# Attention with a routed expert layer: direct rows for head 0, earlier maxima, and the expert layers' end inside the loop

## The edit

Head 0's rows go straight from `parts` to `kM` and `qM`, by copies within SBUF on the SyncE and GpSimd queues; the store and load through DRAM begin with head 1. The low part is one DVE operation with two inputs, and PE's subtracting matmul (`take_part`) and the matrix `minus` are gone. Statistics of group 1 come ahead of the first normalisation, and its power is taken together with those of the weights' norms. Small operations of the masks move from DVE to POOL, and those left on DVE stand among the first five maxima tiles. On PE tile 0 comes before the third key projection, v1 to v3 and base(0); then PE takes two tiles, then two pieces. base(3), low_rank(6), low_rank(7) and all four second() stand in loop steps 0 to 7. Products begin at step 9 with a second one every third step until they have caught up, and `probs` has 26 buffers, not 12. A few short warming matmuls stand in steps 3 and 8. The diff is cut to its core.

```diff
-FIRST_VISIT, ROWS_BEHIND = 5, 4
 NEB = 3
-WARM, WARM_BEFORE, WARM_AGAIN = 18, 10, 3
-Y_STEP = 1
+WARM, WARM_BEFORE, WARM_AGAIN, WARM_ROWS = 18, 10, 3, 4
+LOOP_PIECES = {0: ("base", 3), 1: ("low_rank", 6), 2: ("low_rank", 7), 4: ("second", 0), 5: ("second", 1),
+               6: ("second", 2), 7: ("second", 3)}
+Y_STEP, FIRST_PRODUCTS, CATCH = 7, 9, 3
...
-NPB = 12
+NPB = 26
...
-STORES = ((0, 2), (2, H))
-LOADS = tuple((h, h + 2) for h in range(0, H, 2))
+STORES = ((1, 4), (4, H))
+LOADS = ((1, 2),) + tuple((h, h + 2) for h in range(2, H, 2))
...
+def product_steps():
+    at, u = {}, 0
+    for t in range(FIRST_PRODUCTS, NSTEP):
+        at[u], u = t, u + 1
+        if (t - FIRST_PRODUCTS) % CATCH == CATCH // 2 and t - u >= PV_LAG and u % (2 * STEPS) not in (0, 2 * STEPS - 1):
+            at[u], u = t, u + 1
+    return at
+PRODUCT_STEP = product_steps()
 def due_at(t):
-    return range(t - PV_LAG if t > PV_LAG + 1 else 0, t - PV_LAG + 1) if t > PV_LAG else ()
+    return [u for u, at in PRODUCT_STEP.items() if at == t]
...
-        EXPERTS = [("base", 1), ("fill", "am0"), ("fill", "am1"), ("low_rank", 0), ("low_rank", 1), ("base", 2),
-                   ("low_rank", 2), ("low_rank", 3), ("base", 3), ("low_rank", 4), ("low_rank", 5), ("low_rank", 6),
-                   ("low_rank", 7), ("second", 0), ("second", 1)]
+        PIECES = {2: (("fill", "v1"), ("fill", "v2")), 4: (("fill", "v3"), ("base", 0)), 6: (("fill", "am0"), ("low_rank", 0)),
+                  8: (("base", 1), ("low_rank", 1)), 10: (("fill", "am1"), ("low_rank", 2)), 12: (("low_rank", 3), ("visit", 0), ("base", 2)),
+                  14: (("low_rank", 4),), 15: (("low_rank", 5),)}
...
+        def direct_k(queue, g, part, done=None):
+            at = ROWS * g
+            if part == 0:
+                queue.dma_start(kM[at:at + PAIR_ROWS, 0, :],
+                                parts[0:DH, g, 0:1, :].broadcast_to([DH, 2, G])).then_inc(done or k_direct[g // 2], 16)
+            else:
+                queue.dma_start(kM[at + PAIR_ROWS:at + DOTS, 0, :], parts[0:DH, g, 1, :]).then_inc(done or k_direct[g // 2], 16)
+        def direct_q(queue, g, part, done=None):
+            at = ROWS * g
+            if part == 0:
+                queue.dma_start(qM[at + PAIR_ROWS:at + DOTS, 0, :], parts[0:DH, NG, 0, :]).then_inc(done or q_direct, 16)
+            else:
+                queue.dma_start(qM[at:at + PAIR_ROWS, 0, :], parts[0:DH, NG, :, :]).then_inc(done or q_direct, 16)
...
+            sp.wait_ge(hi_ready, 1)
+            direct_k(sp, 0, 0)
+            sp.wait_ge(hi_ready, 2)
+            direct_q(sp, 0, 0)
+            direct_q(sp, 1, 0)
+            sp.wait_ge(lo_ready, 2)
+            direct_q(sp, 0, 1)
+            sp.wait_ge(lo_ready, 3)
+            direct_k(sp, 1, 1)
+            sp.wait_ge(hi_ready, 4)
+            direct_k(sp, 2, 0)
+            store(0, 0)
+            store(NG, 0)
+            sp.wait_ge(lo_ready, 4)
+            direct_k(sp, 2, 1)
+            sp.wait_ge(hi_ready, 5)
+            direct_k(sp, 3, 0)
+            store(1, 0)
+            sp.wait_ge(lo_ready, 5)
+            direct_k(sp, 3, 1)
+            store(2, 0)
+            store(3, 0)
...
+            pool.wait_ge(lo_ready, 1)
+            direct_k(pool, 0, 1, k_pool)
+            pool.wait_ge(hi_ready, 3)
+            direct_k(pool, 1, 0, k_pool)
+            pool.wait_ge(lo_ready, 2)
+            direct_q(pool, 1, 1, q_pool)
...
-                dve.wait_ge(hi_taken, n + 1)
-                dve.tensor_scalar(parts[:, g, 1, :], psKQ[g], qb if g == NG else kb, None, ALU.add).then_inc(lo_ready, 1)
+                dve.wait_ge(hi_ready, n + 1)
+                dve.scalar_tensor_tensor(out=parts[:, g, 1, :], in0=psKQ[g], scalar=qb if g == NG else kb,
+                                         in1=parts[:, g, 0, :], op0=ALU.add, op1=ALU.subtract).then_inc(lo_ready, 1)
...
+            def best_of(src, best, n):
+                dve.wait_ge(sc_ready, n)
+                then(dve.tensor_reduce(best[:], src[:], AX.X, ALU.max))
+                if n == 2:
+                    dve.wait_ge(ranks_ready, 1)
+                dve.tensor_tensor(eq[:], src[:], bc(best[:]), ALU.is_equal).then_inc(best_ready, 1)
+            def first_of(n):
+                dve.wait_ge(ranks_ready, n)
+                then(dve.tensor_reduce(wmax[:], ranked[n - 1][:], AX.X, ALU.max))
+                return ranked[n - 1][:], bc(wmax[:])
+            statistics(0)
+            statistics(1)
+            normalise(0)
+            statistics(2)
+            normalise(1)
+            statistics(3)
+            normalise(2)
+            low_part(0, 0)
+            low_part(NG, 1)
+            low_part(1, 2)
+            normalise(3)
+            low_part(2, 3)
+            dve.wait_ge(gate_ready, 1)
+            dve.tensor_reduce(mx[:], gate[:], AX.X, ALU.max).then_inc(mx_ready, 1)
+            maxima(0)
+            dve.wait_ge(ex_ready, 1)
+            then(dve.tensor_reduce(sm[:], ex[:], AX.X, ALU.add))
+            dve.reciprocal(rsm[:], sm[:]).then_inc(rsm_ready, 1)
+            maxima(1)
+            best_of(sc, m1, 1)
+            low_part(3, 4)
+            maxima(2)
+            dve.tensor_tensor(mask[0][:], *first_of(1), ALU.is_equal).then_inc(masks_ready, 1)
+            maxima(3)
+            best_of(sc2, m2, 2)
+            maxima(4)
+            dve.tensor_tensor(second_mask[:], *first_of(2), ALU.is_equal).then_inc(second_ready, 1)
+            for m in range(5, NMAX):
...
-            def take_part(g, n):
-                pe.wait_ge(hi_ready, n + 1)
-                pe.wait_ge(minus_ready, 1)
-                pe.matmul(psKQ[g], minus[:], parts[:, g, 0, :], start=False, stop=True,
-                          skip_group_check=True).then_inc(hi_taken, 1)
...
                 if m < 2:
-                    pe.wait_ge(lo_ready, (3, NG + 1)[m])
-                if h % 2 == 0 and qt == 0:
+                    pe.wait_ge(lo_ready, 3 + m)
+                if h == 0 and qt == 0:
+                    pe.wait_ge(q_pool, 16 * (3 if c else 1))
+                    pe.wait_ge(k_direct[c], 16 * (4 if c else 2))
+                    if c == 0:
+                        pe.wait_ge(q_direct, 16 * 3)
+                        pe.wait_ge(k_pool, 16 * 2)
...
+            fill("x0")
+            warm(psKQ[NG - 1], WARM_AGAIN)
+            pe.wait_ge(bank_read, visit_no["x0"] + 1)
+            fill("ga0")
+            pe.wait_ge(scaled, 1)
+            project(0, wk)
+            fill("x1")
+            pe.wait_ge(scaled, 2)
+            project(NG, wq)
+            project(1, wk)
+            fill("x2")
+            fill("ga1")
+            project(2, wk)
+            fill("x3")
+            fill("v0")
+            work = {"base": base, "fill": fill, "low_rank": low_rank, "second": second, "visit": visit}
+            max_scores(0)
+            project(3, wk)
+            for m in range(1, STEPS + LEAD):
+                max_scores(m)
+                for do, which in PIECES.get(m, ()):
                     work[do](which)
...
-                if t <= Y_STEP:
-                    second(FC - 1 - Y_STEP + t)
+                if t in LOOP_PIECES:
+                    do, which = LOOP_PIECES[t]
+                    work[do](which)
+                if t == FIRST_PRODUCTS - 1:
+                    take_bank("spare")
+                    warm(ring("spare"), WARM_ROWS)
```

More of the change, by code:

```diff
@@ L128, in ring_order @@
         order += [(t, 2 * t), (t, 2 * t + 1)]
+        if t == VISIT:
+            order.append((t, "rows"))
+        if t == FIRST_PRODUCTS - 1:
+            order.append((t, "spare"))
     used, bank_of, after = {b: -1 for b in range(NEB)}, {}, {}
@@ L184, in program @@
         mask = [sb(f"mask{s}", [P, GT, E]) for s in range(2)]
+        ranked = [sb(f"ranked{s}", [P, GT, E]) for s in range(2)]
+        second_mask, twice = sb("second_mask", [P, GT, E]), sb("twice", [P, GT, E])
         mx, sm, rsm, m1, m2, wmax, vs, vs2 = (sb(n, [P, GT]) for n in ("mx", "sm", "rsm", "m1", "m2", "wmax", "vs", "vs2"))
@@ L203, in program @@
         psM, psE, psO = ps("psM", [P, 2, 2, G]), ps("psE", [P, NEB, G]), ps("psO", [P, TQ])
-        psKQ = [psM[:, g // 2, g % 2, :] for g in range(NG)] + [psO[:]]
+        psKQ = [psM[:, 0, 0, :], psM[:, 0, 1, :], psM[:, 1, 0, :], psO[:], psM[:, 1, 1, :]]
         x_in = [sem(f"x_in{g}") for g in range(NG)]
@@ L274, in rows_at @@
         def rows_at(h):
+            if h == 0:
+                return bank(ROWS_VISIT)[0:V0, 0:P]
+            if h == 1:
+                return ring("rows")[0:V0, 0:P]
             g = (h - 1) % 2
@@ L318, in place_k @@
                 a, b = LOADS[l]
-                sp.wait_ge(stored[min(l, 1)][g], 16 * 2)
+                sp.wait_ge(stored[min(l // 2, 1)][g], 16 * 2)
                 src = io["k_slots"].rearrange("(h r) s t -> (r s) h t", r=DH)[:, a:b, g * G:(g + 1) * G]
@@ L325, in place_q @@
                 a, b = LOADS[l]
```

(114 more changed lines are left out.)

174 lines of the change are left out of this document (62 added, 112 removed).

## The computation

```python
xn = _layernorm(x, axis=-1)              # x: (2, 2048, 128) f32
# attention, 16 heads of 8 columns
q = _split_heads(xn @ q_w.T + q_b, 16) / scale
k = _split_heads(xn @ k_w.T + k_b, 16)
v = _split_heads(xn @ v_w.T + v_b, 16)
scores = jnp.einsum('bhqd,bhkd->bhqk', q, k)
attn = jax.nn.softmax(scores, axis=-1)
a = merge(jnp.einsum('bhqk,bhkd->bhqd', attn, v)) @ out_w.T + out_b
# experts: E = 8, top 2, d_ff = 512, rank 16
logits = jnp.einsum('bsd,ed->bse', xn, gate_w) + gate_b
top_v, top_i = jax.lax.top_k(jax.nn.softmax(logits, axis=-1), 2)
val_sum = top_v.sum(axis=-1)
for e in range(E):
    gate = (top_i == e).sum(axis=-1) * val_sum
    inter = xn @ wi.T + bi + (xn @ lora_A[e].T) @ lora_B[e].T
    out = out + gate[..., None] * (relu(inter) @ wo.T + bo)
return x + a + out
```

## The kernel as it stood

| | before |
|---|---|
| device time, median of 3 | 199.02 us |
| profiled execution: its own time | 198.64 us |
| its span on the slowest core | 196.8 us |
| spans of the eight cores | 196.3 to 196.8 us |
| granted TensorE clock, mean | 0.990 to 0.993 |
| busy: PE / DVE / ACT / POOL | 177.8 / 171.8 / 158.5 / 100.3 us |
| share of the chain that ended last: DVE / PE / ACT | 65% / 17% / 5% |

### Its profile

One profiled execution on the slowest core, in us unless ns is written; L12 is line 12 of the kernel. 1 busy time (PEld: TensorE's weight loads), 2 busy tenths in 40 slices (PEclk: granted clock), 3 DMA queues, 4 the chain that ended last, 5 costly groups with the idle time before them and its releaser, 6 DMA issues.

```text
span 196.8 us, 4893 instructions; the slowest of 8 cores (196.3 to 196.8 us)
## 1 busy us (share of the span) xinstructions
PE 177.8 (90%) x1756; PEld 70.0 (36%) x1756; DVE 171.8 (87%) x223; ACT 158.5 (81%) x324; POOL 100.3 (51%) x238
## 2 busy tenths in 40 slices
PE   6998989998999999899999899998999998999960
PEld 6945733365323223232233223222322332322350
DVE  3698798999999999999999999999999999929150
ACT  3356443437999999999999999999999999999940
POOL 2780491987737385256518453953565184541020
PEclk9999999999999999999999999999999999999996
DMA  5911267130022111203120000000000000000001
GB/s 139 263 67 30 61 182 219 46 112 3 22 63 57 29 42 55 74 13 88 27 64 5 13 5 2 7 14 3 5 14 7 0 5 13 2 14 6 3 14 39
DMA packets 10222, 9.00 MB, mean 46 GB/s; under 512 B 3318, under 2 KB 9206, under 8 KB 10198
## 3 DMA queue, kind: packets, MB, share of 16 engines
q1 hardware_dynamic: 8006, 8.41, 14.8%
q0 software_dynamic: 2048, 0.15, 0.8%
q10 hardware_dynamic: 144, 0.13, 0.2%
HBM read 5.72 MB, written 2.23 MB: 40 GB/s over the span
## 4 chain that ended last, share of the span: by engine, by line
DVE 65%; PE 17%; issue 5%; ACT 5%; DMA 4%; SPq 1%; POOL 1%; ACTq 0%
DVE pmax L606 60%; ACT probs L748 4%; PE psO L944 4%; DMA x<-in_x 4%; PE psE L891 3%; PE psM L866 3%; PE psE L791 2%; PE psO L898 2%; PE psE L924 1%; DVE parts L551 1%; PE psE L806 1%; DVE xn L543 1%; DVE stats L534 1%; PE psM L924 1%; PE psO L891 1%
## 5 line engine op out<-in xcount | busy, mean ns | idle before, releaser
L606 DVE TENSOR_REDUCE pmax<-psM 128x1 f32<-128x1024 f32 x128 | 145.6, 1212 | 2.8 <-PE psM L866 2.5
L748 ACT ACTIVATE probs<-psE 128x512 f32<-128x512 f32 x244 | 128.0, 602 | 5.7 <-PE psE L924 4.2
L944 PE MATMUL psO<-probs,v_aug 128*26 128x256 f32 x1024 | 80.8, 388 | 2.0 <-ACT x L739 0.4
L924 PE MATMUL psE<-qM,kM 26*128 26x512 f16 x244 | 58.0, 383 | 0.5 <-ACT probs L748 0.5
L483 POOL DMA_DIRECT2D qM<-m_rows x64 | 35.8, 564 | 40.0 <-ACT m_rows L718 40.0
L866 PE MATMUL psM<-kM,qM 24*128 24x512 f16 x256 | 48.9, 384 | 7.0 <-DVE pmax L606 3.7
L866 PEld LDWEIGHTS psM<-kM,qM 24*128 24x128 f16 x256 | 12.1, 91 | 60.4 <-DVE pmax L606 50.0
L944 PEld LDWEIGHTS psO<-probs,v_aug 128*26 128x26 f32 x1024 | 19.4, 103 | 32.1 <-issue 25.1
L447 POOL TENSOR_SCALAR rowmax<-pmax 128x1 f32<-128x1 f32 x64 | 17.9, 286 | 16.4 <-DVE pmax L606 15.4
L924 PEld LDWEIGHTS psE<-qM,kM 26*128 26x128 f16 x244 | 17.1, 91 | 9.5 <-ACT probs L748 6.7
L473 POOL TENSOR_TENSOR amT<-x 26x256 f32<-26x256 f32 x12 | 8.6, 720 | 0.9
(11 more groups left out here) (135 smaller groups left out, 139.0 us busy)
## 6 DMA issues: line engine op xcount, KB each, us to landing
kM<-k_slots SPq DMA_DIRECT2D x32, 48.0 KB
qM<-q_slots SPq DMA_DIRECT2D x32, 48.0 KB
x<-in_x SPq DMA_DIRECT2D x4, 256.0 KB, 5.2
qM<-m_rows POOLq DMA_DIRECT2D x64, 2.0 KB, 1.7
k_slots<-parts SPq DMA_DIRECT2D x4, 224.0 KB, 2.9
w_ffn<-in_w_ffn SPq DMA_DIRECT2D x1, 834.0 KB, 9.0
k_slots<-parts SPq DMA_DIRECT2D x4, 112.0 KB, 3.0
w_end<-in_w_end SPq DMA_DIRECT2D x1, 258.0 KB, 3.0
```

What stands on the lines that cost most here:

```text
L606: dve.tensor_reduce(pmax[:, h % 2, qt, c:c + 1], psM[:, m % 2, :, :], AX.XY, ALU.max).then_inc(m_done, 1)
L748: act.activation(probs[:, n % NPB, :], ring(n), ACT.Exp, scale=SCALE).then_inc(exp_done, 1)
L924: pe.matmul(ring(n), kM[rows, h, j * P:(j + 1) * P], qM[rows, h, :], start=True, stop=True).then_inc(scores_ready, 1)
L944: mm = pe.matmul(tiled(psO[32 * g:32 * g + VROWS, 0:HQ]), v_aug[:, key_tile(s, half), h // 2, w0:w0 + VROWS], share(probs[:, (2 * u + half ...
```

## On the chip

The kernel now needs 2.5% more time.

| | before | changed |
|---|---|---|
| device time, median | 199.08 us (199.0 to 199.21, 4 runs) | 203.94 us (203.36 to 205.33, 4 runs) |
| ratio to before, 95% interval | | 1.0254 [1.0199, 1.0309] |
| profiled execution: its own time | 198.64 us | 205.33 us |
| its span on the slowest core | 196.8 us | 203.5 us (core 3) |
| spans of the eight cores | 196.3 to 196.8 us | 199.4 to 203.5 us |

A forecast was written before the change was run, and what follows sets the result against it. The prediction took VectorE's chain of maxima as the bound and summed 6.3 - 3.3 - 1.5 = 1.5 us gained, giving 197.5 us, with 194.8 to 199.8 us in 8 of 10 cases.

The forecast's parts named there:

- PE's extra work: Seven loop steps with an expert piece and seven catch-up steps, less their neighbours' slack, starve VectorE about 1.5 us more.
- The bound: Where the change acts, VectorE's chain of maxima bounds the kernel; the time moves with the end of the maxima.
- The earlier first tile: Ahead of the maxima: with work removed before it, the first tile starts at 18.2 us, 6.3 us earlier.
- The small operations and the low part on VectorE: Among the tiles VectorE gains one low part (0.74 us) and eight small operations (about 2.6 us), together 3.3 us.
- The prediction's way to the other side: Direct copies land late, head 1's rows miss tile 8: first tile 20 us, catch-up 3 us, time about 200.5 us.

## Afterwards

### Why the prediction was wrong

The prediction said 197.5 us, from a sum of 6.3 us gained by an earlier first tile, 3.3 us given back to small operations of VectorE among the tiles, and 1.5 us given back to PE's extra work. The measured time is 203.94 us against 199.08. The step that failed is PE's extra work, which cost 4.8 us and not 1.5 on a core at full clock. The first tile's gain was also too large, and the fall of PE's clock was no term of the sum.

**The main cause.** The maxima on VectorE still set the end, and they now run through a stretch in which PE can't feed them at their pace. The larger part of the loss is there at full clock. On core 0, whose clock never fell, the first tile starts 4.3 us earlier (19.59, not 23.93 us), but from there to the last one's end it takes 154.7 us, not 147.4. Tiles 0 to 15 stand in front of the loop, tiles 17 to 25 in the loop's steps 1 to 9. By the start of each tile in the traces:

| from the start of the first tile named to the start of the next row's, or the end | core 0 before | core 0 changed | core 3 changed |
|---|---|---|---|
| tiles 0 to 4 | 5.75 us | 8.26 us | 9.68 us |
| tiles 5 to 16 | 15.23 us | 16.04 us | 19.29 us |
| tiles 17 to 25 | 11.00 us | 13.63 us | 13.64 us |
| tiles 26 to 127 | 115.46 us | 116.81 us | 116.86 us |

The rest is lost on the cores whose clock fell. The slowest, core 3, takes 4.7 us more than core 0, nearly all where its clock was half (tiles 4 to 16), with a span of 203.5 us against 199.7. On cores 1, 5 and 7, with spans of 203.1 to 203.4 us, the clock was low for a shorter time, and the rows of tile 4 landed late. On core 1 PE began tile 4 at 26.94 us against 25.14 on core 0, although it had begun tile 0 0.4 us earlier: 2.2 of the 3.4 us by which its span is longer (an estimate from these starts).

With short warming matmuls ahead of tiles 0 and 4 every core kept its clock and the kernel took 202.93 us, still 3.8 us slower than before. With them ahead of tile 4 alone, the two runs in which no core lost its clock took 202.2 us. So some 3.1 us of the 4.9 us are the loss at full clock. The other 1.7 us go with the clock and with the late rows of tile 4 together; no run parts these two.

**The bound: right.** It was said that the chain of maxima sets the time. Its end moved by 6.3 us in the profiled run and the span by 6.7 us.

**The earlier first tile: right in its mechanism, too large.** It was put at 18.2 us, 6.3 us earlier, with the low part of group 1 ready at 15.2 us and some 2.5 us for the direct copies. The eight cores started it between 18.7 and 20.4 us, 3.5 to 5.8 us earlier than the same cores before, since that low part was ready between 15.6 and 16.9 us. On core 0 the gain was 4.3 us: 2.0 us of the forecast are missing.

**The small operations and the low part on VectorE: right, a little large.** They were put at 3.3 us. On core 0 tiles 0 to 4 took 8.26 us against 5.75 us before: 2.5 us.

**PE's extra work: the term that failed in size.** It was put at 1.5 us more than before: seven loop steps with a piece and seven with a second product, less the slack of their neighbours. On core 0 tiles 5 to 16 took 0.8 us more than before, the next nine tiles 2.6 us more and the 102 after them 1.4 us more. That is 4.8 us, not 1.5. It shows three things.

First, more than half of it is in the first steps of the loop, which have hardly a neighbour with slack: nine tiles in a row are late. A step with second() takes 1.41 us, near the 1.36 us assumed. With three of the four second() left out, four tiles went by in 4.62 us. The steps between the pieces have four warming matmuls (1.09 us) instead, but they are not what costs. With them left out, and one piece after each tile in front of the loop, the nine tiles took the same 13.6 us on the two cores whose clock stayed full, and on one of them PE waited 0.56 us for ScalarE's exponentials in their place. And in loop step 2 low_rank(7) waits 0.54 us for ACT: those two tiles are 1.97 us apart.

Second, the stretch in front of the loop was given no term of its own. There a pair of pieces has a dependence inside: PE transposes am, ACT copies it, and low_rank needs the copy at once. The trace of core 0 shows the wait, twice in the stretch (start, length, idle before):

```profile
27.95 0.66 PE L916 MATMUL psE<-ident,am 128*128 128x128 f32 x4
29.28 1.12 PE L1001 MATMUL psO<-amT,w_ffn 128*128 128x512 f32 x2 [0.67 <-ACT amT L780]
```

It cost little against before, where these tiles weren't free either: 0.8 us for the twelve. With one piece after each tile the two waits fell from 1.35 us to 0.6 to 0.7 us together, and the stretch of the maxima still took 154.7 us on the mean of seven cores at full clock.

Third, the seven steps with a second product lie in the last row of the table, which grew by 1.4 us as a whole.

**The clock: not in the prediction at all.** PE waited 1.6 to 3.8 us for tile 4's rows, since the last low part stands behind two tiles on VectorE and on some cores its copy stands behind a store in SyncE's queue. On the five cores on which PE waited 2.2 us or more, its granted clock fell from its full level, 2.4 GHz, to half, 1.2 GHz: on core 3 it was 0.57 of full on the mean from 25 to 37 us, and VectorE got 6.58 us of work done in those 12 us, against 10.41 us on core 0. PE is the engine that feeds VectorE there. In four runs of the changed kernel a core's mean clock was 0.988 or less in 17 of 32 cases; with warming matmuls ahead of tiles 0 and 4 it was so in none of 32, and the time varied by 0.6 us instead of 2.0. The Trainium skill, page "TensorE: Matmul & The Clock Gate", section "HAM oscillation — how this bites in real kernels", describes a kernel whose matmul bursts wait for DMA and begin again at half clock each time. The trace agrees in kind: on these five cores the clock fell behind a wait of 2.2 to 3.8 us for a DMA.

The prediction's way to the other side was near: direct copies that land late, and 200.5 us. It priced the lateness as VectorE's wait alone, which it was in part on cores 1, 5 and 7 (1.1 to 1.4 us), and not as PE's clock. And it looked at tiles 0 and 8, where tile 4 was the one.

What stays open: no run took the loss at full clock back, so it is located by the tiles' starts and not undone. Why the store of q held SyncE's queue three times as long on three cores isn't known. It wasn't tried either to take the last low part and its copy ahead of tile 0, which would remove the hole instead of filling it.

### What to carry to other kernels

When a bounding engine is started earlier, what feeds it must be able to keep up from that moment: sum the feeder's work step by step over the stretch, with waits inside pairs of dependent pieces, and not the total. Look for holes in PE's work in the new order, on every core and not on one alone, because the half clock that can follow them is paid for by every engine that PE feeds (VectorE did 6.58 us of work in 12 us here, not 10.41), and the slowest core sets the time. A piece moved to fill one hole leaves another where it stood. Compare the tiles' starts with the same core before, part by part: what looked costly in front of the loop was there before too.

### What the runs showed of the hardware

- Less PE work can be slower. With three pieces of 1.09 us left out of the loop the time rose from 202.93 to 205.09 us, as the granted clock fell to 0.50 between 55 and 60 us.
- The clock fell behind short holes, and one program did it in some executions only: with warming ahead of tile 4 alone, two runs of 202.2 us with all cores at full clock and two of 204.3 and 204.8 us without.
- The length of the hole alone didn't decide it. In the changed kernel the clock fell behind waits of 2.2 us and more and not behind 1.6 us. In other kernels it fell behind a hole of 1.69 us (warming ahead of tile 4 alone, core 6), and stayed full behind 1.99 us (warming ahead of tiles 0 and 4, core 0) and 2.33 us (one piece after each tile, no warming matmuls in the loop, core 1).
- The same small copy within SBUF landed after about 1.9 us on cores 0 and 1 of one execution, but was issued 1.75 us later on core 1, as a store ahead of it held SyncE's queue for 2.65 us instead of 0.79.
